# Gated cross-attention and expert layer: the last batch's chain by halves, weight splits interleaved, six staging places

## The diff under test

- The chunks of the first matrix and of the others take turns in the order of splits. There are six staging places instead of seven, used in turn: the normalized input tile, three in the part buffers, two in the context buffers. Their first loads start in batch 2. A place is loaded again when its chunk's low part is done.
- In the last batch the layernorm, its store to `out`, and the two halves of the row copies for the send go by halves of the tokens.
- In the last batch ScalarE makes three of the four copies of turned tiles.
- In the list `last` two `wlow` stand before the table instead of six, and seven `whigh` instead of eight; one more `whigh` stands in the attention units.
- The pad rows go from DRAM to DRAM, no longer through SBUF. The first two expert tiles wait for the first 20 chunks only.

```diff
-STAGES = (0, 1, 2, 0, 1, 2, 0, 1, 3, 4, 5, 6, 2, 0, 1, 3)
-SPLIT_ORDER = ([(0, e) for e in range(E)] + [(w, e) for w in (1, 2) for e in range(E // 2)] +
-               [(w, e) for w in (1, 2) for e in range(E // 2, E)])
+SPLIT_ORDER = [chunk for i in range(E) for chunk in ((0, i), (1 + i // (E // 2), i % (E // 2)))]
+SPLIT_ORDER += [(w, e) for w in (1, 2) for e in range(E // 2, E)]
+STAGED = [i for i, (w, _) in enumerate(SPLIT_ORDER) if w]
+PLACES = 6
 def stage_of(i):
-    n = i - E
-    before = [m for m in range(n) if STAGES[m] == STAGES[n]]
-    return STAGES[n], len(before) + 1, before[-1] + E if before else (E - 1 if STAGES[n] == 2 else None)
+    n = STAGED.index(i)
+    return n % PLACES, n // PLACES + 1, STAGED[n - PLACES] if n >= PLACES else None
...
-                if 2 <= v < 4 * NG - 1:
+                if v >= 2:
                     steps.append(("whigh", splits))
...
-    highs, lows = iter(range(splits, NCHUNKS)), iter(range(splits, NCHUNKS))
-    last = ["high", ("yturn", b, NG - 1), "high", ("ynorm", b, NG - 1), ("pturn", b, 0), ("pturn", b, 1), "high", "low", "low",
-            ("proj", b, 0), "high", "low", ("proj", b, 1), ("ln2", b), "high", "low", ("xn2", b), "high", "low", ("gturn", b, 0),
-            ("gturn", b, 1), "high", ("gate", b, 0), ("gate", b, 1), ("top2", b, 0), ("gates", b, 0), ("rank", b, 0),
-            "high", "low", ("scores2", b), ("top2", b, 1), ("gates", b, 1), ("rank", b, 1), ("send", b, 0),
-            ("send", b, 1), ("table",)]
+    highs, lows = iter(range(splits, NCHUNKS)), iter(range(splits - 1, NCHUNKS))
+    last = ["high", "low", ("yturn", b, NG - 1), ("ynorm", b, NG - 1), ("pturn", b, 0), ("pturn", b, 1), "high", "high", "high",
+            "low", ("proj", b, 0), ("proj", b, 1), ("ln2", b, 0), ("ln2", b, 1), ("xn2", b, 0), ("gturn", b, 0), ("xn2", b, 1),
+            "high", ("gate", b, 0), ("gturn", b, 1), ("gate", b, 1), ("top2", b, 0), ("gates", b, 0), ("rank", b, 0),
+            ("send", b, 0), "high", "high", ("scores2", b), ("top2", b, 1), ("gates", b, 1), ("rank", b, 1), ("send", b, 1),
+            ("table",)]
     for step in last:
         steps.append(("whigh", next(highs)) if step == "high" else ("wlow", next(lows)) if step == "low" else step)
     steps += [("whigh", i) for i in highs] + [("wlow", i) for i in lows]
...
+def by_scalar(step):
+    return step[1] < B - 2 or step[1] == B - 1 and step[:3] != ("pturn", B - 1, 0)
...
 def pad_rows(queue, experts):
-            queue.wait_ge(pad_in, 16)
             queue.wait_ge(ends_ready, 1)
             for e in experts:
                 row = queue.value_load(PPOS[0:1, e:e + 1], min_val=e * REGION, max_val=e * REGION + NTOK)
-                queue.dma_start(xs[bass.ds(row, P), :], PAD[:, e, :]).then_inc(spare_out, 16)
+                queue.dma_start(xs[bass.ds(row, P), :], pad[e]).then_inc(spare_out, 16)
...
# SyncE
+                elif step[0] == "whigh" and SPLIT_ORDER[step[1]][0] > 0:
+                    n = STAGED.index(step[1]) + PLACES
+                    if n < len(STAGED):
+                        sp.wait_ge(w_low, step[1] + 1)
+                        stage(STAGED[n])
...
# ScalarE, the high half of the rows to be sent, last batch
+                        nc.scalar.activation(XRB[:, t0:t1, :, 0:D], XN2[:, t0:t1, :].unsqueeze(2).to_broadcast(
+                            [P, t1 - t0, TOPK, D]), ACT.Copy, scale=X_SCALE).then_inc(xhigh_ready, 1)
...
# VectorE, their low half, last batch
+                        for k in range(TOPK):
+                            last = nc.vector.scalar_tensor_tensor(
+                                out=XRH[k][:, t0:t1, D:2 * D], in0=XN2[:, t0:t1, :], scalar=X_SCALE,
+                                in1=XRH[k][:, t0:t1, 0:D], op0=ALU.mult, op1=ALU.subtract)
...
# TensorE
-                    ("pturn", B - 1, 1): (3, PK[0]), ("proj", B - 1, 1): (26, PK[0]), ("gturn", B - 1, 1): (3, PS[0])}
+                    ("pturn", B - 1, 1): (3, PK[0]), ("proj", B - 1, 1): (10, PK[0]), ("gturn", B - 1, 1): (3, PS[0])}
...
-            pe.wait_ge(w_low, NCHUNKS)
+            pe.wait_ge(w_low, SPLIT_ORDER.index((2, E // 2)))
             first = [expert(j) for j in range(3)]
...
+            pe.wait_ge(w_low, NCHUNKS)
             for j in range(4):
                 steady(j, j, again=(j > 1))
```

More of the change, by code:

```diff
@@ L60 @@
 NCHUNKS = 3 * E
-STAGES = (0, 1, 2, 0, 1, 2, 0, 1, 3, 4, 5, 6, 2, 0, 1, 3)
-def stage_of(i):
-    n = i - E
-    before = [m for m in range(n) if STAGES[m] == STAGES[n]]
-    return STAGES[n], len(before) + 1, before[-1] + E if before else (E - 1 if STAGES[n] == 2 else None)
-X_SCALE = 2.0 ** 11
-SPLIT_ORDER = ([(0, e) for e in range(E)] + [(w, e) for w in (1, 2) for e in range(E // 2)] +
-               [(w, e) for w in (1, 2) for e in range(E // 2, E)])
+X_SCALE = 2.0 ** 11
+SPLIT_ORDER = [chunk for i in range(E) for chunk in ((0, i), (1 + i // (E // 2), i % (E // 2)))]
+SPLIT_ORDER += [(w, e) for w in (1, 2) for e in range(E // 2, E)]
+STAGED = [i for i, (w, _) in enumerate(SPLIT_ORDER) if w]
+PLACES = 6
+def stage_of(i):
+    n = STAGED.index(i)
+    return n % PLACES, n // PLACES + 1, STAGED[n - PLACES] if n >= PLACES else None
 C_ID, C_MS, C_MT = 0, P, P + 3 * BAND
@@ L225, in schedule @@
                 steps += {0: [("wturn",)], 1: [("wcast",)]}.get(v, [])
-                if 2 <= v < 4 * NG - 1:
+                if v >= 2:
                     steps.append(("whigh", splits))
                     splits += 1
+            if b == B - 2 and v == 8:
+                steps.append(("wstage",))
             if b + 2 < B:
@@ L257, in post @@
     steps = [[], [("yturn", b, NG - 1), ("ynorm", b, NG - 1)], [("pturn", b, 0), ("pturn", b, 1)],
-             [("proj", b, 0), ("proj", b, 1)], [("ln2", b)], [("xn2", b)], [("gturn", b, 0), ("gturn", b, 1)],
+             [("proj", b, 0), ("proj", b, 1)], [("ln2", b, 0)], [("xn2", b, 0)], [("gturn", b, 0), ("gturn", b, 1)],
              [("gate", b, 0), ("gate", b, 1)], [("top2", b, 0)], [("rank", b, 0), ("gates", b, 0), ("send", b, 0)]]
     if b == B - 2:
-        steps = [[], [("yturn", b, NG - 1), ("ynorm", b, NG - 1)], [("pturn", b, 0)], [("proj", b, 0), ("pturn", b, 1)],
-                 [("proj", b, 1)], [("ln2", b)], [("xn2", b)], [("gturn", b, 0)], [("gate", b, 0)], [("gturn", b, 1)],
-                 [("gate", b, 1)], [("top2", b, 0)], [("rank", b, 0), ("gates", b, 0), ("send", b, 0)]]
+        at = {1: [("yturn", b, NG - 1), ("ynorm", b, NG - 1)], 2: [("pturn", b, 0)], 3: [("proj", b, 0), ("pturn", b, 1)],
+              4: [("proj", b, 1)], 5: [("ln2", b, 0)], 6: [("xn2", b, 0)], 8: [("gturn", b, 0)], 9: [("gate", b, 0), ("gturn", b, 1)],
+              10: [("gate", b, 1)], 11: [("top2", b, 0)], 13: [("rank", b, 0), ("gates", b, 0), ("send", b, 0)]}
+        steps = [at.get(v, []) for v in range(4 * NG)]
     return steps[v] if v < len(steps) else []
@@ L276, in build @@
             pm_use[step] = len(pm_use) + 1
-            by = "ts_ready" if step[0] in ("pturn", "gturn") and step[1] < B - 2 else "pm_free"
+            by = "ts_ready" if step[0] in ("pturn", "gturn") and by_scalar(step) else "pm_free"
             counts[by] += 1
@@ L310, in build @@
         XRH = [XR[:, :, k, 0:D].bitcast(F16) for k in range(TOPK)]
+        XRB = XR[:, :, :, 0:D].bitcast(F16)
         XN2 = sb("XN2", [P, TPB, D])[:, :, :]
@@ L340, in build @@
         TILF, ONE8 = sb("TILF", [P, E]), sb("ONE8", [P, E])
-        late = XN[0:1, :, :, :, :].rearrange("p t b c h -> p (t b c h)")
+        late = VA[0:1, 0, :, :, :].rearrange("p t h c -> p (t h c)")
         PAST, BEF = (late[:, NTILES * E * i:NTILES * E * (i + 1)].rearrange("p (j e) -> p j e", e=E) for i in range(2))
@@ L353, in build @@
         arena = VA[:, :, :, :, :].rearrange("p a t h c -> p (a t h c)")
-        STAGE = [C[:, 0, :, :].rearrange("p t d -> p (t d)"), C[:, 1, :, :].rearrange("p t d -> p (t d)"),
-                 W1S[:, E, :]] + [arena[:, CHUNK * i:CHUNK * (i + 1)] for i in range(4)]
+        parts = PART[:, :, :, :, :].rearrange("p s n b t -> p (s n b t)").bitcast(F32)
+        STAGE = [XN[:, :, :, :, :].rearrange("p t b c h -> p (t b c h)")] + [
+            parts[:, CHUNK * i:CHUNK * (i + 1)] for i in range(3)] + [
+            C[:, i, :, :].rearrange("p t d -> p (t d)") for i in range(2)]
         SIL = arena[:, 0:2 * FI].rearrange("p (n i) -> p n i", n=2)
@@ L365, in build @@
               for half in (W1S[:, E, :], arena2[:, 8 * D:12 * D]) for i in range(2)]
-        PAD = PART[:, :, :, :, :].rearrange("p s n b t -> p (s n b t)").bitcast(F32)[:, 0:E * ROW].rearrange(
-            "p (e r) -> p e r", e=E)
         PT = [bank("PT0"), bank("PT1")]
@@ L406, in build @@
         ctx_in_ready = [sem(f"ctx_in{b}") for b in range(B)]
-        small_in, pad_in, spare_out = (sem(n) for n in (
-            "small_in", "pad_in", "spare_out"))
+        small_in, spare_out = sem("small_in"), sem("spare_out")
```

(74 more changed lines are left out.)

## What the kernel has to compute

```python
B, T, D, H, E, FI, K = 4, 512, 256, 16, 8, 512, 2
q = layernorm(x);  k = v = ctx                       # heads of 16, window |i-j| <= 64
y = softmax(band(q @ k.T / 4)) @ v                   # per head
x = x + tanh(g_xattn) * (y @ W_proj.T + b_proj)
n = layernorm(x)
top, idx = top_k(n @ Wg.T, 2); p = softmax(top)      # routing: 2 of 8 experts per token
f_e = (silu(n @ W1[e].T) * (n @ W2[e].T)) @ W3[e].T
out = x + tanh(g_ffn) * sum over the 2 experts of p_e * f_e(n)
```

## The kernel as it stood

| | before |
|---|---|
| median of 3 runs | 455.22 us (455.22 to 457.69) |
| the profiled execution | 454.33 us |
| its span | 452.0 us |
| TensorE busy | 368.5 us, 82% |
| VectorE busy | 296.5 us, 66% |
| ScalarE busy | 189.4 us, 42% |
| first expert product starts | 287.44 us |

### Its profile

How to read it: one execution, slowest core, us unless ns; L and a number is a source line. 1 busy time by engine, 2 the same in 40 slices (tenths; PEclk the granted TensorE clock), 3 DMA queues, 4 the chain that set the end, 5 groups by cost and what they waited for, 6 DMA issues and landing times.

```text
span 452.0 us, 9847 instructions
## 1 busy us (share of the span) xinstructions
PE 368.5 (82%) x3273; PEld 200.4 (44%) x3277; DVE 296.5 (66%) x694; ACT 189.4 (42%) x322; POOL 134.9 (30%) x106
## 2 busy tenths in 40 slices
PE   2488697899866899789688850899999999999980
PEld 1133354457533475446353440345555554455540
DVE  5377789966889669965887899354445554555540
ACT  2000353454542545356777543144444444444430
POOL 1061043000308202240204526014443433434443
PEclk9855599999998999989889955799999999999997
DMA  5994289939516947220126935268988878778664
GB/s 164 243 274 128 63 276 419 240 111 353 196 36 195 282 101 224 83 75 1 48 69 195 393 135 189 49 118 149 157 116 153 138 129 143 130 135 139 118 105 46
DMA packets 103258, 71.41 MB, mean 158 GB/s; under 512 B 72159, under 2 KB 94495, under 8 KB 103199
## 3 DMA queue, kind: packets, MB, share of 16 engines
q1 hardware_dynamic: 88230, 57.90, 47.8%
q0 software_dynamic: 7728, 11.44, 13.5%
q10 hardware_dynamic: 7260, 1.55, 2.1%
HBM read 30.26 MB, written 13.42 MB: 97 GB/s over the span
## 4 chain that ended last, share of the span: by engine, by line
PE 52%; DVE 29%; DMA 8%; issue 4%; POOL 3%; SPq 2%; ACT 1%; POOLq 0%; ACTq 0%; DVEq 0%
PE PT L1332 12%; PE PS L1332 11%; DVE MX L929 6%; PE PY L1343 4%; PE PS L1211 4%; PE PM L1343 3%; DVE MXW L993 3%; PE PK L1246 2%; PE PY L1267 2%; PE PK L1251 2%; PE PS L1204 2%; PE PY L1345 2%; SPq L477 2%; PE PM L1345 2%; DVE PART L923 2%
## 5 line engine op out<-in xcount | busy, mean ns | idle before, releaser
L758 ACT ACTIVATE PR<-PK 128x384 f32<-128x384 f32 (+1 forms) x128 | 66.2, 544 | 74.5 <-PE PK L1251 74.0
L707 POOL DMA_INDIRECT out<-PR,XG x39 | 61.0, 1564 | 104.7 <-DMA out<-PR,XG 64.4
L929 DVE TENSOR_REDUCE MX<-PS 128x3 f32<-128x480 f32 (+1 forms) x96 | 55.6, 598 | 21.5 <-PE PS L1211 20.4
L1246 PE MATMUL PK<-CB 128*128 128x384 bf16 (+1 forms) x128 | 49.0, 383 | 4.8 <-DMA QS<-MT 2.8
L693 POOL DMA_INDIRECT xs<-XR,POS x32 | 35.4, 1105 | 46.6 <-DVE XR L1093 34.3
L1251 PE MATMUL PK<-QS,KS 99*128 99x192 bf16 (+1 forms) x256 | 48.9, 274 | 0.0
L811 ACT ACTIVATE VA<-VA 128x512 f16<-128x512 f32 x39 | 24.6, 630 | 56.8 <-DVE VA L1118 56.8
L1121 DVE TENSOR_TENSOR VA<-VA 128x512 f16<-128x512 f32 x39 | 27.0, 692 | 27.2 <-ACT VA L811 27.2
L1204 PE MATMUL PS<-CB 128*128 128x96 bf16 (+3 forms) x192 | 27.6, 230 | 16.1 <-DVE MX L929 12.5
L1267 PE MATMUL PY<-PR,VA 128*32 128x192 f32 (+1 forms) x512 | 39.8, 378 | 0.7 <-ACT PR L758 0.7
L1211 PE MATMUL PS<-KS,QS 96*32 96x160 bf16 (+2 forms) x1024 | 40.1, 257 | 0.0
(11 more groups left out here) (203 smaller groups left out, 635.5 us busy)
## 6 DMA issues: line engine op xcount, KB each, us to landing
W1S<-w SPq DMA_DIRECT2D x27, 512.0 KB, 6.1
QS<-PART SPq DMA_DIRECT2D x42, 128.0 KB, 3.2
KS<-PART SPq DMA_DIRECT2D x36, 128.0 KB, 3.4
C<-w SPq DMA_DIRECT2D x8, 512.0 KB, 5.3
VA<-w SPq DMA_DIRECT2D x5, 512.0 KB, 9.5
X<-x SPq DMA_DIRECT2D x4, 512.0 KB, 8.0
W1S<-ctx_t SPq DMA_DIRECT2D x4, 512.0 KB, 6.1
C<-ctx_in SPq DMA_DIRECT2D x4, 512.0 KB, 7.6
```

Of the source, the lines that this page charges most:

```text
L707: pool.indirect_dma_start(out[:, :], bass.IndirectOffsetOnAxis(XG[:, j, 0:1].bitcast(U32), 0), YO[:, j % 4, :], None, compute_op=ALU.add). ...
L758: nc.scalar.activation(PR[:, n % P_BUFS, 2 * pair:2 * pair + 2, 0:w], PK[pair][:, 0:2 * w].rearrange("p (h q) -> p h q", h=2), ACT.Exp).th ...
L929: nc.vector.tensor_reduce(MX[:, b % 2, t, heads.start:heads.stop:DB], max_bank(i)[0][:, 0:nh * BAND].rearrange("p (h c) -> p h c", h=nh), ...
L1246: nc.tensor.matmul(bank_, ident_b, CB[:, C_MT + c0:C_MT + c0 + w].unsqueeze(1).to_broadcast([P, 2, w]), start=True, stop=False, skip_group ...
```

## Forecast, written ahead of the run

One serial chain, through late weight loads, ScalarE's copy and pad-row stores, was taken to bound the kernel: first expert product 8.4 us later, less 1.5 us for overlap, giving 462 us, range 456 to 467.

## Timing with the edit

New time over old: 1.0167, so slower.

The kernel after takes 464.38 us (461.34 to 466.01, 4 runs), the kernel before 455.22 us (454.88 to 457.69, 4 runs). The ratio is 1.0167, with a 95% interval of 1.0128 to 1.0207: slower by 1.7%, which is 7.6 us of 455.22. The medians lie 9.2 us apart. The profiled execution of the kernel after is its slowest run, 466.01 us with a span of 464.2 us; the span of before is 452.0 us, so the two traces lie 12.2 us apart, more than the times do.

A forecast was written before the change was run, and what follows sets the result against it.

The forecast's parts named there:

- last load: Load of the last weight chunk, behind the table: issued near 278.3, 3.6 us after the table, landed 5.5 us later at 283.8.
- last split copy: ScalarE's 1.1 us copy of the last loaded weight chunk: ended at 274.1 before, now near 285.
- four pad-row stores issued: ScalarE issues its four pad-row stores only after its last copy; alone they were given 4 us.
- their landing: Pad-row stores land 2.5 us after their issue, at 291.5; every engine that reads the sorted rows waits for them.
- first product: First expert product, 4.3 us after the last landing: at 295.8 instead of 287.4, 8.4 us later.
- The table's end: End of VectorE's work on the table of tiles: 4 us earlier, near 274.7 instead of 278.7.
- the product rate: Rate of TensorE's expert products after the first one: taken as unchanged.
- The allowance for overlap: 1.5 us taken off the 8.4 us delay of the first expert product, because loads and stores may overlap better.

## Looking back

### Why the prediction was right, and where it was off

**The main cause.** The kernel is slower because the last three weight chunks are loaded only after low parts that now stand behind the table, and the stores of the pad rows stand in the queues behind these chunks' loads (SyncE) and copies (ScalarE). All loads of sorted rows wait for the pad rows. With only the pad-row stores put ahead of the three chunks the kernel took 453.2 us, 0.9918 of the time of before, against 1.0167 of the change as made: 11.2 us. The first expert product then started 10.95 us after the table and not 19.70. In the kernel before, with four low parts put behind the table and nothing else changed, the time rose to 1.0243 of before (466.12 us) by the same sequence, so that step is enough by itself. The prediction named this mechanism, and it is the one that the runs show.

**The direction and the size.** 462 us were forecast, with 456 to 467 as the range, and 464.38 measured: 6.8 us of loss forecast, 7.6 by the ratio and 9.2 by the medians. The forecast chain was last load, last split copy, four pad-row stores issued, their landing, first product. Each link was there. They were forecast at 278.3, 285, 289, 291.5 and 295.8, and the trace has 281.5, 287.75, 292.0, 293.9 and 297.6.

**Where the sum was off.** That the total came so near is in part luck, since its errors have opposite signs. The chain began 3.2 us later than forecast. Its links were 1.4 us shorter in all, 16.1 us from the issue of the last load to the first product where 17.5 were reckoned: the load took 5.08 us for 5.5, the landing after the last issue 1.9 for 2.5, and from there to the first product it was 3.7 us for 4.3; only the issues took longer, 4.3 us for 4. And from the first product to the end the trace has 2.1 us more, where nothing was forecast. The profiled execution was the slowest of the kernel's four runs, so part of these two late terms may belong to that execution.

**The table's end.** It was forecast 4 us earlier, near 274.7, and came 0.9 us earlier, at 277.9. Measured from the last attention output, the chain to the table did shorten, by 3.0 us (33.68 to 30.67). The rest is the start of that stage, 2.2 us later in the profiled execution. That later start is not shown to be of the change. Three traces of kernels with the list of the kernel after up to there have the last attention output at 245.20, 246.04 and 247.22 and the table's end at 275.09, 277.32 and 277.89; two with the list of before up to the last attention output have it at 245.06 and 247.71. So the forecast of 274.7 was too early by 0.4 to 3.2 us, depending on the execution.

**What the halves and ScalarE's copies brought.** Moving four low parts behind the table in the kernel before shortened the stage from 33.68 to 30.18 us. With the whole change it took 30.67 us, and 29.89 and 31.28 in two more traces with the same list. So the traces show no gain from halving the norm and from the three copies on ScalarE, within the 1.4 us by which these three differ. Neither was run alone. The batch 2 steps that the change moved later made no difference that can be seen either: with them moved back the stage took 29.88 us and the kernel 463.93 us, 1.0186 of before.

**A term that was left out: the clock.** The forecast held the product rate unchanged. In the kernel after TensorE works on filler products until 284.1 and is then idle for 13.47 us; its granted clock is 0.50 of full speed from 290 to 298, which is the lower of its two levels, 1.2 GHz, and 0.54 from 298 to 302, nearly all of it at that level; from 302 it is 1.00. The first twelve expert products take 4.76 us, against 3.21 before, and the rate is the same afterwards. That is 1.6 of the 2.1 us that the trace has more from the first product to the end. The windows of the kernel after (stretch, its length, busy us of each engine, granted clock, DMA share, GB/s):

```profile
290.00:294.00 4.00, 0.00 (x0) 0.00 (x0) 0.00 (x0) 0.00 (x0) 0.00 (x0) 0.50 0.41 99
294.00:298.00 4.00, 0.41 (x2) 0.21 (x3) 0.00 (x0) 0.00 (x0) 0.00 (x0) 0.50 0.20 34
298.00:302.00 4.00, 4.00 (x12) 1.47 (x11) 0.00 (x0) 0.69 (x1) 0.00 (x0) 0.54 0.41 79
302.00:306.00 4.00, 4.00 (x20) 1.83 (x19) 2.32 (x4) 1.37 (x3) 0.00 (x0) 1.00 0.16 33
```

The Trainium skill, "TensorE: Matmul & The Clock Gate", section "What's actually happening", says that the gate knows these two levels and goes by how busy the array has recently been. The trace agrees: the granted clock is 0.50 at the end of the 13.47 us without a product, and 1.00 from 302 on, when products have been running since 297.59. With the filler products put right before the first expert product, those twelve took 3.68 us, and the kernel's time did not change measurably (1.0165 of before). So the clock is a matter of 1.1 to 1.6 us in the traces and is not confirmed in the times.

**The allowance for overlap.** 1.5 us were taken off in case loads and stores overlapped better than reckoned. The links did turn out 1.4 us shorter, but not by overlap: load, copy, issue and landing followed one another as forecast, since the stores on ScalarE's queue cannot be issued before its copy, and each of three durations was a little shorter. The allowance came out for a reason other than the one given.

### What to carry to other kernels

A queue that walks a common list in order puts every later transfer behind the slowest earlier one. When work is moved off a chain, follow what it frees: here a low part frees a staging place, the place starts a load, the load feeds a copy, and a small store that everyone awaits stood behind that copy. Stores that need only early results belong ahead of whatever waits for late ones; the change with that one correction is 0.8% faster than the kernel before, where without it it is 1.7% slower.

### What the runs showed of the hardware that was not expected

Issuing the pad stores from two queues at once took 6.4 us, where one queue after the other had taken 9.1. With SyncE and ScalarE issuing together from 270.6, and GpSimd issuing sends beside them, SyncE's four took 4.58 us and ScalarE's 6.11 us; one after the other it was 4.52 us and 4.5 us. So only ScalarE's took longer, and the whole difference is in its first store, whose issue took 2.34 us against 0.70; the later ones took the same (0.57 and 0.53). A long first issue also occurs alone: in the kernel before with four low parts moved, where the stores come from SBUF, SyncE had issued its last one by 285.3, and ScalarE's first, begun at 285.83, took 2.46 us. What makes it long stays open.

The landing of the last store, with 1.5 MB of weight loads in flight, took 5.74 us instead of 2.40, and the last send landed 5.8 us after its issue began instead of 3.0. The Trainium skill, "DMA: Bandwidth & Descriptors", section "Issuing engines are not separate DMA queues", says that transfers from different issuing engines end up on the same 16 DMA engines and interleave. The longer landings (5.74 us against 2.40) agree with it; no run took the weight loads away to show that they are the cause.

The moment at which the attention units end moved by up to 2.7 us between traces of kernels that are alike up to that point. What causes it stays open.
